# Another order of the same steps on every engine of an attention and mixture-of-experts kernel

## The diff under test

The five strings of `ORDER` are written anew. Each has the same letters, each as often as before, so the same steps are done with the same operands and sizes; only their places among the other kinds of the same engine differ, and with them the banks that they get. No function is changed. The letters that matter here: on `pe`, `s` score, `e` escore, `v` values, `g` gate, `u` up, `d` and `r` the down product, `t` the transposition of a routed chunk's rows, `n` the transposition of the maxima; on `sp`, `i` and `j` the load and the save of an expert's split weights, `q` the load of a key head, `w` the load of an expert's weights, `x` the load of a routed chunk's rows, `y` the load of a token tile's expert results, `r` the load of the residual input, `s` the store; on `dve`, `m` whatever empties the next `ps_m` bank, `y` the mix of the expert results, `z` the residual.

```diff
 ORDER = {
     "pe":
-        "xppppppppgguuxsspxsspspssppppspxpppspdsdpsgurssprspspsgguudnrspspespepsspdpssprpgsesudgesusgsusgrudssgrs"
...
-        "swwsesggueeusstegusgsusdeesreevesedeesseeressevseeedeeesdrreseseevseeseseeseveeeeenesseeeeveseeseseeees"
-        "veseseeseesseeveesseeseeseveseeeeeeeeneveeeeeeeeveeoeeeleeeveeowwvlowwlww",
+        "xppppppppguguxssssppxspsppxpssppsppsdppsrpgsusdrpspspsgguundsrpspesppespspdpspessggussurdgsesugssrussgds"
...
+        "swwseegsugsusetsegusgusdeeseeeveesdesereereveessedseseseseesveseesedresreeseeesveeeeeeneeveeseseeseesses"
+        "vesseseeeesesvseeeesseeeesveeseeeeeeneeveeeeeoeeeveeeeelveeeoeewwvlowwlww",
     "dve":
...
-        "msmmsmmmmmmmmmmmmmmsmmmsmmssmmmmmmmmmmmmmmmssmmmsmsmmmmmmmmmmmmmmmmmmmmmyyymmmmmyyymmmyzmzmmyyymyyyyyyyyy"
-        "myyyyyymyzmzyzyzyyyyzzf",
...
+        "mmsmmmsmmmmmmmmmmsmmmmsmmmmsmmsmmmmmmmmmmmmmsmmsmmssmmmmmmmmmmmmmmmmmmmmzmmmmmmzmmymmymyyymmmmmyyyyyyymyyyy"
+        "yymyyyyyzzymyyzyyyzyzzf",
...
     "sp":
-        "aaaaaaaaaaaaijoqifijjijiijijijjqxwwxwxxwxwxwwxxwxxwwxwxqxwxwwwxxwxwxwwxxrwxxwxwwyyyyyyyyyyyryyyryssysrss"
+        "aaaaaaaaaaaaiijoqfjiijjiijijijqjxwxwxwxxwrwxxwwxwxxwxwwqxxwwxwxwxwxwxwxwxxwwxxwwyyyyyyyyyyryyysrsyyrsss"
         "sss",
 }
```

More of the change, by code:

```diff
@@ L165 @@
-        "reoevesetsesedesseresevedseresesesesegeuessevegesuesestseevseeggeuuedenesederereveeseedsesvsrdrsotslsese"
-        "swwsesggueeusstegusgsusdeesreevesedeesseeressevseeedeesesdrreseseevseeseseeseveeeeenesseeeeveseeseseeees"
-        "veseseeseesseeveesseeseeseveseeeeeeeeneveeeeeeeeveeoeeeleeeveeowwvlowwlww",
-    "dve":
[L169 to L176, removed]
-        "myyyyyymyzmzyzyzyyyyzzf",
@@ L178 @@
-    "act":
[L179 to L189, removed]
@@ new lines @@
+        "xppppppppguguxssssppsxpsppxpssppsppsdppsrpgsusdrpspspsgguundsrpspesppespspdpspessggussurdgsesugssrussgds"
+        "surseesgsudssgrussegsddssrusesgrssgududrngssudsrrgssgusdsrdsseeuressgssdsusrsdsgsrsusdsgsesussvsgsusedsr"
+        "sgesusersgesuesgsdursdversesdsrdessgeuregessedueskeesvseedgeesreeuroekeveenseedseerseesvegeseueeesesgses"
+        "esevseseseuesgesvuessesesdsrsdsesesgsesersesvsesesdsesesesesrsesgsesusesuseesvsesdsesesesdesesrsgsesvess"
+        "euseesresgessuesdsrodeevngseesueesesesrseesvsesegsdseesusesessesesvsesgseesusesersedsesvesesgesseusesesv"
@@ new lines @@
+        "sesgsedsesresesueseoesevsesersesesesesdesesgsersesvsesdesesuesesvseesdseeregerneesuseevseesdeesgsseessus"
+        "esvesesgessusesesdesesvessersesesesgseesusesvsesegeouenesrseesgsesuseesdsesvsessesesdesersesevsesersetes"
+        "gsesesvsseuesdseesgseesrsedsesvsseerstesdseesuesesdeesdsvseserrseesggueedrenesvsseessressusesdsesesesesv"
+        "sesdreoergenesusseessvsseestsesdseesrsesgsedsreeugevneesteseuseesvsesedsesggseessussrseesdseressevseoese"
+        "ustesesdssvsesersgsesuseesdsrgseseusesesvsesdesestesrsesgsesdesrueventsesegsuesesdseersesegesegsuussvdes"
@@ new lines @@
+        "erseseesstesvseesdseesrseedsreesgsuseesvsegseusetesoeesvsesedseesgeseusesevesegseeurseesdeoesresveessdes"
+        "esrestesedsesvesresesgesesueestsevesesgeseuoeevneesgessedesersesesusseesvsesegdesesresestesesvesdseersee"
+        "suseesvsesegseesusesedgseseureoevnesesetsesvesesdesegeseuesegsesurdeesvsesesrsesetsesevseseddseserseress"
+        "egesesuseesvsetsesgesuseesvsesegesseuesegseusedeseveesserdesesersesevsesdesesrestesedsesvesesresgesetses"
+        "eueveoegneusesegeseuseesvegeseudeessedrresestsvessedesseresdesrseevsseegsegesseuessueesvestseesgeseguede"
@@ new lines @@
+        "rdureesvseoestesedesseveesdgeerresseuegessevesesuesetsesevesesgeeguueendesereseveedseesrtesevssdodrlrses"
+        "swwseegsugsusetsegusgusdeeseeeveesdesereereveessedseseseseesveseesedresreeseeesveeeeeeneeveeseseeseesses"
+        "vesseseeeesesvseeeesseeeesveeseeeeeeneeveeeeeoeeeveeeeelveeeoeewwvlowwlww",
+    "dve":
+        "aanaxharrhhvhlnrnmmxssmhmnmxrmhrmvlmrmmrmxrmsmmvmlmrsmsmmmrmrmvmlmmrmsbmsmmmmsmmsmmmmsmmmsmmmsmmmmsmmsms"
+        "bmmmsmmmmsmmmmsmmmmmmsmmmmmmsmmsmmmmmsmmmsmmkmmmmmssmmkmsmmsmkmmmkmsmmmmkmmmmmmsmmmkmmsmmmmmmmmmmmmmmbmm"
+        "smmmmmmmmmmmsmmmmmmmmmmmmmsmmmmmsmmmmmmmmmmmmmsmmmmmmmmmsmmmmmmmmmsmmmmsmmmmmmmmmmmmmsmmmmmmmmmmmmmmmmmm"
+        "msmmmmsmmmmmmmmsmmmmmmmmmmmbmmsmmmmmmmmsmmmmmsmmmmmmmmmmsmmmmmmmmsmmmmmmmmmmmmmmmmmmsmmmmmmmmmsmmmmmmmmm"
+        "msmmmmmmmmmsmmmmmmmmmsmmmmmmmmmmmsmmmmmmmsmmmmmmmmmmsmmmmmmmmsmmmmmmmmmmsmmmmmsmmmmmmmmmmsmmmmmmmsmmmmmm"
+        "msmmsmmmmmmmmmmmmmmsmmmmmmmsmmmmmsmmmmmsmmmmmmmmmmmmmmmmmsmmmmmmsmmmmmmmmmsmmmmmmmmmmmmmmsmmmmmmmmmsmmmm"
+        "mmsmmmmmmssmmmmmmmmmmmmmmmmmmmsmmmmmmmmsmmmmsmmmmsmmmmmmmmmmmmmmmmmmsmmmmmsmmsmmmsmmmmmmmmmmmmmmmmmsmsmm"
+        "mmsmmmsmmmmmmmmmsmmmmsmmmmsmmsmmmmmmmmmmmmsmsmmssmmmmmmmmmmmmmmmmmmmzmmmmmzmmymmymyyymymmmmyyyyyyyymyyyy"
+        "yymyyyyyzzymyyzyyyzyzzf",
@@ new lines @@
+    "act":
+        "abbhhhccacchacxacbhbuuggxhccscctccxccccscugxcsuuggccsccccseeugugseuegtsugsugdeugisusegsugeseugugugssdtus"
+        "geugsugseusgugeseuiegtesugedseseusougegeeeueegseuegeeeeeesseuedeeeegeeeeeeeeeuesekeeeegeeeoeesuegeieueee"
+        "eeesgeseeeeeeeuegeeeeeeuiegeeseeuegesedueesgeeeeseeueeeeogeeeeeeeueeesegeeeesueegeeueeieeesegeeeeeeeeeee"
+        "seeiedeeueeuggeeseeeeeeeeeeuseegeeieeeeoeseeeuegueegeeseeeeuiegeeeeeueeeegeseeeeeeugeeseeeeeedeejeeseesu"
+        "geeeeseeeeejeuegeeseeueegeeseedeoeseeeugeeeeeeusgeedeseejeeeeeeugeeedeejseeuegeoeeesugeeeeedeseeuegjeese"
+        "eugeeeeseugdeeesejeeeedugeejeseuegeeeeeesuuggeeeeeesedeeseejeeodeeeuegeeueesegeeejeeeeoeuegeeseeuegeseee"
+        "deeeseeeoeejeeedeeuegeeeeseejeeuegeeeeeeeusgeeeeeeeeseedejeeeeugeeeeoseeeeueegedueeeesegjeeeeseeuegeeuge"
+        "eseeeeseedjeeeeeeedeeugeeeesejueegeeeeueegeseueeeeegeeesedeeeseeeoeejeedeeeeeugeejeeueeegesueegeseeueeeg"
+        "seedeseeeoeejeedeeeeeueguegeejeeseseeuegudegeseeeeseejeeeedeeeuegeeeueegeejeesseeueegeeueegeeeessdojeele"
+        "wweedugugjeseugusgeseeeeeeeeeedeeeeeeeeseeeeeedeeeeeeeeeeeeeeeeeeeeoeeeeeeeeeeeeeeeeeeeeeeeeeeeeeeeeeeee"
+        "eeoeleeeeewwolwwlww",
@@ L190 @@
     "pool":
[L191 to L194, removed]
+        "hlhlhlhhllhhllchhmlhlhllhhilihclhlihilhllhhlhlhcliclhihlhlihlihllcchhclclthhtttttilliihtittttchtilchltch"
@@ L195 @@
+        "itciilhtltmhtlthiiltiiltthhtiiliihtlcccltcihiithlittthtliihiitttlhlhlhclhlclcchlhlhhlylyccchclhlyhlhylhy"
+        "lyhlyyhlcychclyhclhlccycyhclhccclhclhyylyhlhyylyhcclycchylhlhlhhyyllyyyhlhcclhcyclhlyyyychchllhcchllyyhy"
+        "hllyhylhlyhhyllcchchcllyyhhlyhlhylyyylyyccccccfcccfcccfffff",
     "sp":
-        "aaaaaaaaaaaaijoqifijjijiijijijjqxwwxwxxwxwxwwxxwxxwwxwxqxwxwwwxxwxwxwwxxrwxxwxwwyyyyyyyyyyyryyyryssysrss"
+        "aaaaaaaaaaaaiijoqfjiijjiijijijqjxwxwxwxxwrwxxwwxwxxwxwwqxxwwxwxwxwxwxwxwxxwwxxwwyyyyyyyyyyryyyysrsyyrsss"
```

## The computation

```python
xn = layernorm(x)                                   # (1, 2048, 256)
# attention: 16 query heads, 4 key heads, head size 16, rope, causal
q, k, v = xn @ Wq + bq, xn @ Wk + bk, xn @ Wv + bv
p = softmax(where(causal, rope(q) @ rope(k).T * D**-0.5, min))
attn = (p @ v) @ Wo
# routed experts: 8 experts of width 176, the top 2 of each token
probs = softmax(xn @ gate_w.T); top_w, top_i = top_k(probs, 2); top_w /= sum(top_w)
moe = sum over the two experts of top_w * (silu(xn @ w_gate) * (xn @ w_up)) @ w_down
# one shared expert of width 704
shared = (silu(xn @ sw_gate) * (xn @ sw_up)) @ sw_down * sigmoid(xn @ shared_gate_w)
out = x + attn + moe + shared
```

## The kernel as it stood

| what | value |
|---|---|
| time of the three runs | 576.52 us (576.24 to 578.5) |
| the profiled execution, and its span in the profile | 576.1 us, 574.3 us |
| TensorE (PE) busy | 519.0 us, 90% |
| VectorE (DVE) busy | 497.7 us, 87% |
| ScalarE (ACT) busy | 468.6 us, 82% |
| GpSimd (POOL) busy | 297.8 us, 52% |
| chain that ended last | PE 69%, DVE 15%, issue 5%, DMA 4%, ACT 4% |
| load of an expert's weights, 1280 KB, from issue to landing | 5.8 us, 23 times |
| load of a token tile's two expert results, 256 KB | 5.6 us |

### Profiler output for the unedited kernel

The page is one execution under the profiler, slowest core; times in us unless marked ns, Lnnn a source line. Parts: engine busy times, 40 slices in busy tenths (PEclk is TensorE's granted clock), DMA queues, the critical chain, the costliest instruction groups (busy, mean ns, idle before and its releaser), DMA issues.

```text
span 574.3 us, 11897 instructions
## 1 busy us (share of the span) xinstructions
PE 519.0 (90%) x3738; PEld 319.3 (56%) x3738; DVE 497.7 (87%) x1044; ACT 468.6 (82%) x1082; POOL 297.8 (52%) x380
## 2 busy tenths in 40 slices
PE   0779999989999989899899999999999999989961
PEld 0446888754455545556566566566555655654340
DVE  8989999988999999999799999889989877556984
ACT  4876665878689888898888889999989999889971
POOL 5022576458496787615254565463545734754253
PEclk9889999999999999999999999999999999999987
DMA  8401204605042453660335551853337256423723
GB/s 256 134 25 42 78 3 137 254 1 171 14 162 91 152 202 113 195 210 1 121 110 175 193 190 52 247 138 120 135 125 238 98 150 232 142 99 103 255 74 111
DMA packets 36286, 76.79 MB, mean 134 GB/s; under 512 B 11392, under 2 KB 25728, under 8 KB 32080
## 3 DMA queue, kind: packets, MB, share of 16 engines
q1 hardware_dynamic: 32992, 67.89, 36.4%
q0 software_dynamic: 3232, 8.15, 4.1%
HBM read 53.45 MB, written 25.07 MB: 137 GB/s over the span
## 4 chain that ended last, share of the span: by engine, by line
PE 69%; DVE 15%; issue 5%; DMA 4%; ACT 4%; SPq 1%; POOL 0%; POOLq 0%; ACTq 0%; DVEq 0%
PE ps_m L1237 20%; PE ps_e L1259 16%; PE ps_gu L1314 11%; PE ps_d L1334 9%; DVE mx L1063 5%; PE ps_o L1277 5%; DMA goes_to<-scr_s 4%; ACT prob L825 2%; PE ps_m L1240 2%; DVE y_all L1124 2%; PE ps_m L1286 1%; PE ps_gu L1259 1%; DVE stats L928 1%; PE ps_gu L1294 1%; DVE cmat L1075 1%
## 5 line engine op out<-in xcount | busy, mean ns | idle before, releaser
L1063 DVE TENSOR_REDUCE mx<-ps_m 128x1 f32<-128x512 f32 (+3 forms) x640 | 363.4, 605 | 45.1 <-PE ps_m L1240 19.1
L825 ACT ACTIVATE prob<-ps_e 128x512 bf16<-128x512 f32 (+3 forms) x592 | 298.2, 546 | 40.2 <-PE ps_e L1259 34.4
L1237 PE MATMUL ps_m<-k_z,q_st 128*128 128x512 bf16 (+3 forms) x640 | 220.3, 353 | 4.4 <-DVE qte L1086 1.5
L1259 PE MATMUL ps_e<-qte,k_z 128*128 128x512 bf16 (+3 forms) x592 | 199.8, 352 | 2.4 <-ACT prob L825 1.7
L734 POOL TENSOR_TENSOR work<-u_sb,work 128x256 f32<-128x256 f32 x94 | 68.6, 731 | 107.7 <-DVE work L1112 105.7
L1237 PEld LDWEIGHTS ps_m<-k_z,q_st 128*128 128x128 bf16 x640 | 61.7, 97 | 76.7 <-DVE mx L1063 52.7
L1259 PEld LDWEIGHTS ps_e<-qte,k_z 128*128 128x128 bf16 x592 | 56.2, 97 | 60.0 <-ACT prob L825 37.4
L747 POOL TENSOR_TENSOR h_lo<-work,h_hi 128x256 fp32r<-128x256 f32 x63 | 46.0, 730 | 55.1 <-ACT h_hi L861 54.7
L1314 PE MATMUL ps_gu<-x_r,ws_gu 128*128 128x256 f32 x352 | 67.1, 316 | 1.1 <-DVE owner L1058 0.7
L724 POOL TENSOR_SCALAR_AFFINE_SELECT prob<-prob 128x512 bf16<-128x512 bf16 x64 | 41.3, 649 | 46.9 <-ACT prob L825 45.0
L1314 PEld LDWEIGHTS ps_gu<-x_r,ws_gu 128*128 128x128 f32 x352 | 52.5, 195 | 5.9 <-issue 2.5
(11 more groups left out here) (139 smaller groups left out, 615.9 us busy)
## 6 DMA issues: line engine op xcount, KB each, us to landing
we<-scr_w SPq DMA_DIRECT2D x23, 1280.0 KB, 5.8
scr_w<-we SPq DMA_DIRECT2D x8, 1280.0 KB, 6.5
land<-in_wex SPq DMA_DIRECT2D x8, 640.0 KB, 4.9
scr_s<-in_blank SPq DMA_DIRECT2D x1, 2967.0 KB, 12.4
land<-scr_s SPq DMA_DIRECT2D x23, 128.0 KB, 5.0
ws_gu<-scr_y SPq DMA_DIRECT2D x10, 256.0 KB, 5.6
x_in<-in_x SPq DMA_DIRECT2D x8, 256.0 KB, 3.7
out<-y_all SPq DMA_DIRECT2D x8, 256.0 KB, 2.2
```

What stands on the lines that cost most here:

```text
L825: nc.scalar.activation(prob[:, n % P_RING, off:], e_bank(step)[:, off:], ACT.Exp, scale=SCALE).then_inc(e_exp, 1)
L1063: nc.vector.tensor_reduce(mx[:, i % TPB, h, kb:kb + 1], ps_m[:, slot % M_BANKS, 0:width(i, kb)], AX.X, ALU.max).then_inc(m_free, 1)
L1237: mm = pe.matmul(bank, q_st[:, g % HALF, i * P:(i + 1) * P], k_z[:, g % HALF, h, kb * BLK:kb * BLK + w], start=True, stop=kb < qb)
L1259: mm = pe.matmul(e_bank(step)[:, off:], k_z[:, BLOCKS[b][0] % HALF, h, j * P:(j + 1) * P], qte[:, b % QTE_RING, off:], start=True, stop=True)
```

## A guess before measuring

TensorE was taken to bound the kernel where the change acts. Gains of 2.5 us (rows), 1.5 us (turns) and about 1 us (start), less 1 us at the end, gave 4 us: 576.5 to 572.5 us, range 564 to 580 us.

## On the chip

Run time went down by 0.8%.

The kernel with the new order takes 571.67 us (median of five runs, 570.73 to 575.19) against 576.51 us: a ratio of 0.992, with a 95% interval of 0.9894 to 0.9946, so between 3.1 and 6.1 us less.

What follows compares the result with a forecast made beforehand.

Steps and rivals of the forecast that it cites:

- TensorE bounds the middle, and an order can only win its idle time.: Between 60 and 530 us PE is busy 453.99 of 470 us; its busy time stays, leaving 16.0 us idle to win.
- 2.5 of the 3.8 us of waits for rows.: Middle of the kernel: four TensorE waits for routed chunks' rows, 3.8 us together, of which 2.5 us would be won.
- 1.5 of the 5.2 us at the turns: Middle: two waits from maxima to shifted scores, 3.7 and 1.5 us, of which 1.5 us would be won.
- 1 us at the start.: Between 20 and 40 us: about 1 us of TensorE's 4.0 us of idle time would be won.
- 1 us lost at the end: End: two loads of expert results instead of one stand behind the first two stores, costing 1 us.
- the way to 582 us: End: stores waiting for final additions hold back the last two loads; VectorE's mixing ends some 6 us later, about 582 us.

## Looking back

### Why the prediction was right, and where its sum was not

The forecast was 572.5 us, and 571.67 us were measured. The main cause is what the forecast put first: in the order before, the rows of four routed chunks were loaded behind those chunks' expert weights, and TensorE stood for them. With these four loads alone put ahead of the weights, the old kernel took 572.55 us in place of 576.5 us, which is 0.9943 of its time (0.9924 to 0.9961), where the whole new order reaches 0.992 (0.9894 to 0.9946). With the four loads alone put back behind the weights, the new kernel took 586.7 us. The two intervals of the gains overlap, so in the time the rest of the new order is not told apart from nothing; by the middles of the ratios the four loads bring 3.3 of 4.6 us, and by the medians 3.95 of 4.84 us.

Two things keep such a load back, and both are in the trace: SyncE does not issue it until the weights before it may be loaded, which waits for an earlier down product (the third chunk's rows were issued at 277.7 us in the order before and at 249.1 us in the new one), and once issued it lands later behind 1280 KB. In the run with the four loads put ahead, the rows of chunks 6 and 14, issued 0.4 us behind another chunk's weights, landed 5.3 us after their issue, and those of chunk 22, issued away from any weights, 2.1 us after it. The Trainium skill, "DMA: Bandwidth & Descriptors", section "Queues, rings and completion order", says that on each DMA engine "descriptors are consumed in ring order". The trace agrees: in the order before, the third chunk's rows, issued 0.4 us behind its weights, let TensorE go on 6.1 us later, and those weights took 5.8 us from issue to landing.

**TensorE bounds the middle, and an order can only win its idle time.** Right. Between 196 and 500 us, where its clock was granted at 1.00 throughout, TensorE's busy time rises from the kernel before

```profile
196.00:500.00 304.00, 294.38 (x2160) 177.35 (x2159) 265.71 (x512) 272.23 (x635) 160.23 (x209) 1.00 0.47 152
```

to the kernel after

```profile
196.00:500.00 304.00, 301.28 (x2215) 182.22 (x2213) 267.12 (x525) 278.63 (x651) 167.03 (x216) 1.00 0.49 158
```

so it does 6.9 us more work in this stretch. With the four loads of rows moved alone, it does 2.9 us more:

```profile
196.00:500.00 304.00, 297.27 (x2185) 179.53 (x2184) 267.94 (x517) 275.14 (x640) 161.75 (x211) 1.00 0.48 156
```

The other 4.0 us come from the rest of the new order. As the whole order ends up little faster than the four loads alone, about as much was lost again elsewhere, 0.9 us of it between 60 and 196 us (131.67 us busy in place of 132.56) and most of it after 500 us.

**2.5 of the 3.8 us of waits for rows.** The cause was right, the size too small: with these loads alone moved 3.95 us were won by the medians, and TensorE's later steps were 4.1 to 4.3 us earlier. Why only a part was counted, the prediction does not say; for the gain itself it gave two reasons, that the two kinds of loads are interleaved otherwise and that the transpositions which need the rows come later. The first holds. The second holds for one chunk alone: in TensorE's string the transposition of one of the four chunks stands 11 letters later, and those of the other three 12, 6 and 1 letters earlier.

**1.5 of the 5.2 us at the turns, where TensorE waits for VectorE's shifted maxima.** Not shown as a gain of that kind. With the steps of the two longest of these waits moved seven and six places later, alone, the kernel took 577.33 us, and about the same idle time stood at the next steps that ask VectorE. In the new order these waits are gone together with a rearrangement of all engines around them. Between 200 and 250 us, where the two longest were, the kernel before has

```profile
200.00:250.00 50.00, 46.56 (x329) 26.70 (x328) 48.02 (x89) 43.08 (x94) 32.50 (x41) 1.00 0.52 163
```

and the kernel after

```profile
200.00:250.00 50.00, 49.42 (x346) 28.72 (x346) 47.53 (x94) 44.73 (x98) 36.49 (x45) 1.00 0.59 195
```

so TensorE is busy 2.9 us longer there while VectorE works no more than before. This is the largest part of the 4.0 us above, but no run has it alone. Between 60 and 196 us the new order waits more for VectorE's maxima (3.1 us where it was 0.6), and from 196 us on hardly at all.

**1 us at the start.** It did not come: 16.04 and 16.01 us busy between 20 and 40 us.

**1 us lost at the end, and the way to 582 us.** Wrong in its mechanism. Two loads of expert results now do stand behind the first two stores, but those stores are issued at 539.8 and 544.4 us, and the two loads at once after them, at 544.8 us; in the kernel before, the last such load was issued only at 556.6 us. From the beginning of TensorE's last product to the end of the span it takes 12.6 us as against 12.8. Most of what was given back after 500 us came before that. TensorE stands 2.32 us for the weights of the last routed chunk, which the new order asks for at 494.4 us and uses at once, and its clock then falls, as these two windows of the kernel after show:

```profile
499.90:503.30 3.40, 1.08 (x8) 0.83 (x8) 0.21 (x1) 1.49 (x4) 2.34 (x3) 1.00 0.17 69
503.30:506.70 3.40, 3.40 (x16) 2.66 (x15) 1.14 (x4) 1.71 (x5) 1.44 (x2) 0.50 0.11 39
```

At half the clock, 3.4 us of products cost about 1.7 us more than at the full one. That is an estimate from the second row; it was not tested what the kernel takes without this wait. The clock is also lower between 545 and 560 us (0.73 in place of 0.89), at a cost that was not tested either. So the forecast of the time owes something to luck: the rows were put too low, a gain in the middle was larger than forecast, and a loss after 500 us, which the sum had for another reason and at 1 us, took about as much back.

### What to carry to other kernels

In a queue of transfers that is served in order, look for the small load that stands behind a large one whose condition is late and that is needed soon after. Putting it ahead cost nothing here, where its own condition was met earlier, and four such letters, moved alone, gave most of what a new order of five engines gave. Ask for each named wait of the busiest engine who ends it: here the waits for transfers that could be issued earlier were won, while two waits for VectorE, itself 96% busy, moved to the next steps that needed it when TensorE's step alone was put later; they went only when all engines were ordered anew. An order that leaves less slack between a load and its use pays more for each transfer that is late: the same four letters cost 4.0 us in the old order and 15 us in the new one.

### What the runs showed of the hardware that was not expected

A stand of TensorE can cost more than its length, and not every stand does. In the kernel after, the clock of TensorE was granted at 0.50, which is 1.2 GHz, for 3.4 us soon after the 2.32 us stand shown above. With the rows put back behind the weights in the new order, TensorE stood three times for rows, 2.98, 5.47 and 2.52 us, the ends of which lie at 287.44, 332.89 and 429.25 us:

```profile
284.40:287.40 3.00, 0.06 (x2) 0.00 (x0) 0.42 (x1) 1.20 (x3) 2.49 (x4) 1.00 0.97 319
287.40:291.00 3.60, 3.56 (x29) 2.70 (x30) 2.74 (x6) 2.30 (x5) 1.35 (x2) 1.00 0.32 75
...
324.80:329.90 5.10, 2.62 (x24) 1.52 (x22) 2.75 (x7) 2.83 (x7) 0.89 (x2) 1.00 0.55 180
329.90:336.70 6.80, 3.81 (x15) 2.54 (x16) 2.07 (x3) 2.13 (x5) 1.31 (x2) 0.50 0.36 116
...
428.90:432.30 3.40, 3.05 (x13) 2.17 (x14) 1.12 (x2) 1.25 (x3) 0.69 (x1) 0.50 0.06 11
```

In the first two of these windows the stand of 2.98 us left the clock at 1.00. During the stand of 5.47 us the clock fell, 3 us before its end, and was at half for 6.8 us, in 3.81 us of which TensorE worked; near the end of the stand of 2.52 us it fell for 3.4 us. The 6.9 us of work at half the clock cost about 3.4 us, which is an estimate from the two rows. In this run too TensorE stood for the last routed chunk's weights, 2.16 us, and there the clock stayed at 1.00. The Trainium skill, "TensorE: Matmul & The Clock Gate", Part 1, says that "the default state is throttled, and activity releases the throttle". The three falls agree with that, and the stand of 2.98 us, longer than two of those at which the clock fell, shows that the length of a stand alone did not decide it here. Over the five runs of the kernel after, the slowest, 575.19 us, also has the lowest mean granted clock, 0.970, and the two fastest, 570.73 and 571.15 us, the highest, 0.980 and 0.981.
